# Lookups ahead of the transposes in a recommendation tower, and a first tile looked up in raw fp32 tables

### Which function is being tuned?

```python
# 26 tables of 1,000 to 125,000 rows x 128, ids (2048, 26), 2048 samples, all fp32
e = jnp.stack([tbl_f[ids[:, f]] for f in range(26)], axis=1)          # (2048, 26, 128)
combined = jnp.concatenate([r_dense_features[:, None, :], e], axis=1) # (2048, 27, 128)
inter = jnp.einsum('bnd,bmd->bnm', combined, combined)[:, TRIU_I, TRIU_J]   # 351 pairs
z = jnp.concatenate([r_dense_features, inter, r_dense_features], axis=1)    # (2048, 607)
h = jnp.maximum(z @ W_top1 + b_top1, 0.0)      # 512
h = jnp.maximum(h @ W_top2 + b_top2, 0.0)      # 256
y = h @ W_top3                                 # (2048, 1)
```

### What does the change do?

In each half the order becomes: first two lookups, a transpose group, (a layer), two more lookups, and then the other four transpose groups, with the layers between; ScalarE copies in the same order. In pair 0 the tables "A" load first and are looked up first. The lookups in "B" for tile 0 alone (`i` = -1) come after two transpose groups, with the raw fp32 tables in one product for each chunk in place of two fp32r products with the split tables. The tables' temporary homes are changed to fit, VectorE and ScalarE split the "B" tables later, and the weights load after those lookups. TensorE runs 18 products of the identity with itself, into PSUM that nobody reads, before the first lookups. The last pair no longer has an order of its own. The bookkeeping of semaphores and one-hot buffers (`turn`, `half_before`, `next_two`) follows the new order and is cut here.

```diff
@@ -63,7 +63,8 @@
     MAXC = max(LC)
-    HOME = ("early", "gout", "gout", "gout", "featT", "featT", "featT", "early")
+    NB = NL - NA
+    HOME = ("featT", "featT", "featT", "gout", "gout", "gout", "early", "early")
@@ -82,20 +83,20 @@
         return out
-    USES = (("T", 0, 0), ("A", 0), ("T", 0, 1), ("T", 0, 2), ("T", 0, 3), ("A", 1), ("T", 0, 4),
-            ("T", 1, 0), ("B", 0), ("T", 1, 1), ("T", 1, 2), ("T", 1, 3), ("B", 1), ("T", 1, 4))
-    LAST_USES = USES[:11] + (("B", 1), ("T", 1, 3), ("T", 1, 4))
-    PRO = 2
+    USES = (("A", 0), ("T", 0, 0), ("A", 1), ("T", 0, 1), ("T", 0, 2), ("T", 0, 3), ("T", 0, 4),
+            ("B", 0), ("T", 1, 0), ("B", 1), ("T", 1, 1), ("T", 1, 2), ("T", 1, 3), ("T", 1, 4))
+    FIRST_USES = (("A", 0), ("T", 0, 0), ("A", 1), ("T", 0, 1), ("B", 0, -1), ("T", 0, 2), ("B", 1, -1), ("T", 0, 3),
+                  ("T", 0, 4)) + USES[7:]
     STEADY = len(USES)
+    PRO = len(FIRST_USES) - STEADY
     assert PRO % 2 == 0 and STEADY % 2 == 0
     def place(use, i):
-        if isinstance(i, int) and i < 0:
+        if isinstance(i, int) and i <= 0:
+            p = FIRST_USES.index(use + (-1,) if i else use)
+            return p % 2, p
+        p = USES.index(use)
         return p % 2, PRO + STEADY * i + p
...
@@ -348,14 +353,14 @@
             load_idx(0, 0)
             load_dense(0, 0)
             sp.dma_start(ids_all[:], ids.rearrange("(p t) f -> p t f", t=TILES)).then_inc(s_ids, 16)
-            for x in range(NA, NL):
+            for x in range(NL):
                 load_table(x)
-            load_idx(0, 1)
-            load_dense(0, 1)
-            for x in range(NA):
-                load_table(x)
+                if x == 1:
+                    load_idx(0, 1)
+                    load_dense(0, 1)
             for x in IN_EARLY:
                 sp.wait_ge(s_tab_l[x], 1)
+                sp.wait_ge(s_half, half(x, -1, HALF - 1) + 1)
             sp.dma_start(w_raw[0:ZP, 0:ZC, :], W1p).then_inc(s_w1, 16)
@@ -478,9 +483,6 @@
                 nc.vector.tensor_tensor(w1_l[:, ZC, :].bitcast(fp32r), w_raw[:, ZC, :], w1_h[:, ZC, :],
                                         ALU.subtract).then_inc(s_w1_l, 1)
-            for x in range(NA, NL):
-                one_hots(x, -1)
-                table_rest(x)
             for x in (0, 1):
                 one_hots(x, 0)
                 table_rest(x)
@@ -491,17 +493,26 @@
                     one_hots(x, i)
                     if first:
                         table_rest(x)
-                for x in (4, 5):
-                    one_hots(x, i)
+                if first:
+                    for x in range(NA, NL):
+                        one_hots(x, -1)
+                    for x in range(NA, NL):
+                        table_rest(x)
+                    for x in IN_GOUT:
+                        dve.wait_ge(s_tab_l[x], 1)
+                one_hots(4, i)
+                if not first:
+                    one_hots(5, i)
                 for u in (0, 2):
                     gram(i, 0, u)
                 if first:
-                    sum_weights()
+                    one_hots(5, i)
                 if from_pair(i, 1):
                     split_pairs(i - 1)
                 for x in (6, 7):
                     one_hots(x, i)
                 if first:
+                    sum_weights()
                     split_weights()
                 if not final(i):
                     for x in (0, 1):
@@ -602,30 +613,38 @@
-            for x in range(NA, NL):
+            for x in IN_FEATT:
                 round_table(x)
-            for k in range(2):
-                looked_up(("B", k), -1)
-            for x in range(NA):
-                round_table(x)
             def pair(i):
+                first = static(i) and i == 0
                 if from_pair(i, 1):
                     act.wait_ge(s_zd_l, i)
                     act.wait_ge(s_gram, 2 * UNITS * i)
-                transposes(0, 0, i)
-                if static(i) and i == 0:
+                if first:
                     for x in IN_FEATT:
                         act.wait_ge(s_tab_l[x], 1)
                 looked_up(("A", 0), i)
+                if first:
+                    round_table(3)
+                transposes(0, 0, i)
+                if first:
+                    round_table(4)
+                looked_up(("A", 1), i)
                 transposes(0, 1, i)
+                if first:
+                    round_table(5)
+                    looked_up(("B", 0), -1)
                 transposes(0, 2, i)
-                transposes(0, 3, i)
-                looked_up(("A", 1), i)
-                transposes(0, 4, i)
                 if from_pair(i, 2):
                     relu2(i - 2)
-                if static(i) and i == 0:
+                if first:
+                    round_table(6)
+                    round_table(7)
+                    looked_up(("B", 1), -1)
+                transposes(0, 3, i)
+                transposes(0, 4, i)
+                if first:
                     for x in IN_GOUT:
                         act.wait_ge(s_tab_l[x], 1)
                 for u in (1, 3):
@@ -634,38 +653,33 @@
                     split_pairs(i - 1)
                 if from_pair(i, 2):
                     take_y(i - 2)
-                if static(i) and i == 0:
+                looked_up(("B", 0), i)
+                transposes(1, 0, i)
+                if from_pair(i, 1):
+                    relu1(i - 1, 0)
+                looked_up(("B", 1), i)
+                transposes(1, 1, i)
+                if from_pair(i, 1):
+                    relu1(i - 1, 1)
+                transposes(1, 2, i)
+                if first:
                     round_weights()
                     act.wait_ge(s_w2, 64)
-                transposes(1, 0, i)
-                looked_up(("B", 0), i)
-                transposes(1, 1, i)
-                transposes(1, 2, i)
-                if from_pair(i, 1):
-                    relu1(i - 1, 0)
+                transposes(1, 3, i)
                 if final(i):
-                    looked_up(("B", 1), i)
-                    relu1(i - 1, 1)
-                    transposes(1, 3, i)
                     split_dense(i)
                     split_pairs(i, 0)
-                    transposes(1, 4, i)
-                    for u in (1, 3):
-                        gram(i, 1, u)
+                transposes(1, 4, i)
+                if not final(i):
+                    split_dense(i)
+                for u in (1, 3):
+                    gram(i, 1, u)
+                if final(i):
                     act.wait_ge(s_gram_v, 2 * TILES)
                     act.wait_ge(s_gram_a, 2 * TILES)
                     act.wait_ge(s_zld[1], 64 * (PAIRS - 1))
                     for j in range(LANES // 2, LANES):
                         store_lane(act, 1, j)
-                else:
-                    transposes(1, 3, i)
-                    looked_up(("B", 1), i)
-                    transposes(1, 4, i)
-                    if from_pair(i, 1):
-                        relu1(i - 1, 1)
...
@@ -681,9 +695,15 @@
         @block.tensor
         def _(pe):
+            pe.wait_ge(s_ident, 1)
             pe.wait_ge(s_ident16, 1)
             pe.wait_ge(s_blank, 1)
-            pe.wait_ge(s_ids16, NL)
...
@@ -698,20 +718,26 @@
             def lookup(x, i, bank):
                 out = ps_t[:, bank, (x % 2) * 2 * P:(x % 2) * 2 * P + width(x, i)]
-                if static(i) and i == (-1 if x >= NA else 0):
+                plain = static(i) and i < 0
+                if plain:
+                    pe.wait_ge(s_table[x], 32)
+                    products = (raw[x].rearrange("p (c d) -> p c d", d=D),)
+                else:
+                    products = [t[:, FIRST[x]:FIRST[x] + LC[x], :].bitcast(fp32r) for t in (tab_h, tab_l)]
+                if static(i) and i == 0:
                     pe.wait_ge(s_tab_h[x], 1)
                     pe.wait_ge(s_tab_l[x], 1)
                 for e in range(HALF):
                     if e and x % 2 == 0 and not (final(i) and x + 2 >= NL):
-                        spread_ids((x + 2) % NL, i + (x + 2) // NL)
+                        spread_ids(*next_two(x, i))
                     pe.wait_ge(s_onehot, half(x, i, e) + 1)
                     c = LC[x] // HALF
                     for k in range(c):
-                        for part in (tab_h, tab_l):
-                            last = nc.tensor.matmul(out, part[:, FIRST[x] + e * c + k, :].bitcast(fp32r),
-                                                    onehot[:, buffer(x, e), k, 0:width(x, i)].bitcast(fp32r),
-                                                    start=(e == 0 and k == 0 and part is tab_h),
-                                                    stop=(e == HALF - 1 and k == c - 1 and part is tab_l))
+                        hot = onehot[:, buffer(x, e), k, 0:width(x, i)]
+                        for n, part in enumerate(products):
```

(100 more changed lines are left out.)

### Where does the old version spend its time?

The page is one execution under the profiler, slowest core; times in us unless marked ns, Lnnn a source line. Parts: engine busy times, 40 slices in busy tenths (PEclk is TensorE's granted clock), DMA queues, the critical chain, the costliest instruction groups (busy, mean ns, idle before and its releaser), DMA issues.

```text
span 403.6 us, 10594 instructions
## 1 busy us (share of the span) xinstructions
PE 347.0 (86%) x4244; PEld 328.5 (81%) x4244; DVE 200.3 (50%) x218; ACT 187.6 (46%) x292; POOL 279.7 (69%) x296
## 2 busy tenths in 40 slices
PE   1978888888969898797989799997989798899797
PEld 1977777788959898696979698897979697799696
DVE  5757696655435655461555546462455455240200
ACT  3254454445544545353545435553546455353342
POOL 6778777777777777777777777777777777774000
PEclk9999999899999999998999989998999999899899
DMA  7956253433342424242252524242242424242030
GB/s 210 267 140 189 57 111 71 98 79 86 73 101 63 101 63 89 78 89 71 59 107 63 107 63 89 78 89 72 59 106 63 103 60 92 68 91 58 7 52 1
DMA packets 70856, 35.55 MB, mean 88 GB/s; under 512 B 56549, under 2 KB 64853, under 8 KB 70834
## 3 DMA queue, kind: packets, MB, share of 16 engines
q1 hardware_dynamic: 60142, 16.15, 19.0%
q0 software_dynamic: 9216, 18.89, 18.2%
q10 hardware_dynamic: 1476, 0.19, 0.4%
HBM read 29.22 MB, written 5.98 MB: 87 GB/s over the span
## 4 chain that ended last, share of the span: by engine, by line
POOL 62%; issue 22%; PE 13%; ACT 1%; DMA 1%; POOLq 0%
POOL emb L403 62%; PE ps_t L711 3%; PE ps_g L745 2%; PE ps_m L772 1%; PE ps_m L784 1%; PE ps_t L772 1%; PE ps_m L793 1%; PE ps_t L731 1%; PE ps_g L849 1%; PE ps_t L849 1%; DMA emb<-in_tbl_dram,idx 1%; PE ps_g L784 0%; ACT featT L534 0%; DMA idx<-in_ids_dram 0%; PE ps_g L860 0%
## 5 line engine op out<-in xcount | busy, mean ns | idle before, releaser
L403 POOL DMA_INDIRECT emb<-in_tbl_dram,idx x288 | 278.8, 968 | 89.1 <-issue 87.5
L437 DVE TENSOR_TENSOR onehot<-ps_id,row 125x1024 fp32r<-125x1024 f32 (+3 forms) x136 | 153.6, 1187 | 102.9 <-PE ps_id L694 98.9
L711 PE MATMUL ps_t<-onehot,tab_h 125*128 125x256 f32 (+1 forms) x562 | 155.0, 310 | 6.6 <-DVE tab_l L448 5.5
L711 PE MATMUL ps_t<-onehot,tab_l 125*128 125x256 f32 (+1 forms) x562 | 148.8, 299 | 0.0
L711 PEld LDWEIGHTS ps_t<-onehot,tab_h 125*128 125x128 f32 x562 | 117.8, 210 | 8.0 <-issue 6.1
L711 PEld LDWEIGHTS ps_t<-onehot,tab_l 125*128 125x128 f32 x562 | 117.9, 210 | 0.0
L534 ACT COPY featT<-ps_t 128x512 f32<-128x512 f32 (+1 forms) x96 | 91.5, 1014 | 37.5 <-PE ps_t L731 36.5
L542 ACT COPY featT<-ps_t 128x256 f32<-128x256 f32 x64 | 38.4, 711 | 112.6 <-PE ps_t L711 112.6
L731 PE MATMUL ps_t<-ident,emb 128*128 128x128 f32 x304 | 49.5, 285 | 33.5 <-DMA emb<-in_tbl_dram,idx 27.1
L731 PEld LDWEIGHTS ps_t<-ident,emb 128*128 128x128 f32 x304 | 34.8, 145 | 41.0 <-issue 27.4
L745 PEld LDWEIGHTS ps_g<-featT 128*54 128x54 f32 x2048 | 55.1, 132 | 13.2 <-ACT featT L534 9.3
(11 more groups left out here) (65 smaller groups left out, 171.7 us busy)
## 6 DMA issues: line engine op xcount, KB each, us to landing
gram_dram<-gout SPq DMA_DIRECT2D x62, 91.1 KB
emb<-in_tbl_dram,idx POOLq DMA_INDIRECT x288, 2.5
z_raw<-gram_dram SPq DMA_DIRECT2D x32, 58.5 KB
gout<-in_tbl_dram SPq DMA_DIRECT2D x3, 448.0 KB
emb<-in_r_dense_features_dram SPq DMA_DIRECT2D x16, 64.0 KB, 1.9
featT<-in_tbl_dram SPq DMA_DIRECT2D x2, 448.0 KB
early<-in_tbl_dram SPq DMA_DIRECT2D x2, 448.0 KB
z_raw<-gram_dram SPq DMA_DIRECT2D x16, 52.0 KB
```

The costliest lines, as they stand in the source:

```text
L403: pool.indirect_dma_start(emb[:, b, k, x, :], None, tables[n - 1][:, :], bass.IndirectOffsetOnAxis(ap=idx[:, b, n - 1:n], axis=0),).then_i ...
L437: nc.vector.tensor_tensor(onehot[:, buffer(x, e), 0:c, 0:w].bitcast(fp32r), numbers, mine, ALU.is_equal).then_inc(s_onehot, 1)
L711: last = nc.tensor.matmul(out, part[:, FIRST[x] + e * c + k, :].bitcast(fp32r), onehot[:, buffer(x, e), k, 0:width(x, i)].bitcast(fp32r), ...
```

### How long did it take before?

| | before |
|---|---|
| time, median of 3 (range) | 404.12 us (403.68 to 404.49) |
| the profiled execution | 405.45 us, its span 403.6 us |
| busy in the span | TensorE 347.0 us, GpSimd 279.7, VectorE 200.3, ScalarE 187.6 |
| TensorE's mean granted clock | 0.969 |
| 288 gathers: busy, mean, idle before them | 278.8 us, 968 ns, 89.1 us (87.5 of it "issue") |
| chain that ended last | GpSimd's gathers 62%, issue 22%, TensorE 13% |
| moved by DMA | 35.55 MB, mean 88 GB/s |

### Faster or slower?

Change in run time: +1.1%.

The changed kernel takes 408.49 us (median of 4 runs, 407.45 to 411.05), beside 404.31 us for the kernel before: a ratio of 1.011 with a 95% interval of 1.0067 to 1.0152. It is slower by 4.2 us; I had forecast 400.8 us, faster by 3.3.

What follows compares the result with a forecast made beforehand. It took GpSimd's gather issue to bound the kernel: with the final products at 372.7, 3.3 us earlier, and the 27.6 us behind them unchanged, 404.1 less 3.3 gave 400.8 us, range 399.0 to 403.7.

Steps and rivals of the forecast that it cites:

- GpSimd's gathers bound the kernel, and nothing in the change touches their pace: Whole kernel: 288 gathers, almost all issued 1.25 us apart, bound it; GpSimd waits for nobody, idling at most 0.3 us at once.
- The 27.6 us from the final interaction products to the end are unchanged: End of the kernel: from the start of the final interaction products to the span's end, still 27.6 us.
- The final products start at 372.7, 3.3 us earlier: Last pair: the final interaction products start at 372.7 instead of 376.02, soon after the last gather lands.
- 371.3 and 0.5 and 0.8: Before the final products: last gather's data land at about 371.3, then a transpose of 0.5 and a copy of 0.8 us.
- 350.1: Last pair: tile 0's products start near 350.1, after its last gather lands near 348.7, a transpose group and a copy.
- TensorE's idle time is filled when the lookups go first: Last pair: lookups first fill TensorE's idle time, such as 2.17 us for a gather and 2.94 us behind ScalarE.
- The strongest case for slower: First tiles: transposes behind both lookup sets free tile 0's buffer 8 us late, shifting later gathers; about 409 us; slower 0.10.
- The start is off the path: Prologue: raw-table and identity products lie off the path; GpSimd needs tile 0's buffer back only after 36 gathers, 45 us.

### Why was the prediction wrong?

The change made the kernel slower, 404.31 to 408.49 us (ratio 1.011, 1.0067 to 1.0152), and the main cause is TensorE's clock in the last 30 us. Between the last layer product and the final interaction products the new order leaves TensorE nothing but transposes, in two short sets. It idles 1.1 us behind the first and 2.2 us behind the second, the granted clock falls to 0.50 from 378 to 384 us and again from 394 to 398, and 30.4 us pass from the start of the final interaction products to the end; with the clock full it is 26.4. The 4.0 us are 2.35 in the interaction products (5.95 against 3.60 us) and 1.6 in layer 2 (3.51 against 1.89). With nothing but 9 products that nobody reads put into the idle time, the changed kernel took 404.86 us, level with the kernel before (ratio 1.0007, 0.9975 to 1.0039).

The clock is not all of the difference between the two profiles, 5.6 us. The kernel before also lost 1.2 us to it (4.78 against 3.60), so its share there is 2.8 us; the other 2.8 are a later start of the final products, and that start moved by as much between profiles of kernels with the same order. And the clock is not why the forecast gain of 3.3 us failed to come: with the clock full the changed kernel was level and not faster.

- **"GpSimd's gathers bound the kernel, and nothing in the change touches their pace"**: right on the pace. The last gather was issued at 369.58, 368.64 before. Over the other kernels it moved from 368.07 to 370.91 whatever was done, so up to 3 us of any difference between the starts in two single profiles are worth little.
- **"The 27.6 us from the final interaction products to the end are unchanged"**: the step that failed and made the kernel slower instead of level. They became 30.4 us, and I had treated the stretch as fixed work when the row for 4.78 us of interaction products, beside 3.60 for the same products one tile earlier, already showed that its start was run at a lowered clock. I read 2.94 us of idle time ahead of it as time to be won, and did not ask what it does to the clock.
- **"The final products start at 372.7, 3.3 us earlier"**: the step that failed and took away the gain. They started at 378.8 in the profile, and at 375.2 to 377.6 in the other kernels with the change's order of transposes and layers. (The forecast's own terms, 371.3 and 0.5 and 0.8, add up to 372.6.) Two terms were too small. Behind the last layer product I counted one transpose and one copy, 1.3 us; ScalarE's queue there holds a relu of 0.84, copies of 2.07, splits of 0.91 and a copy of 0.83, 4.7 us in all to the start of the products. And the products of tile 0, the first tile of the last pair, started at 355.1, not at 350.1. A pair takes TensorE and ScalarE 44.4 us in this order, against about 45 for the gathers, so a delay is made good slowly; which delay it was, from pair 0 or from a half-rate stretch, is argued and not shown. With the layers' products put between the last transpose groups, and two of ScalarE's relus behind the copies that they stood ahead of, the two starts were 349.7 and 372.9, as predicted, and the rest of the span was 26.4 us, in one of the fastest executions (401.12 us). Over ten the time was 403.34 us (ratio 0.9966, 0.9926 to 1.0005), level with the kernel before, so most of the forecast gain did not come there either.
- **"TensorE's idle time is filled when the lookups go first"**: the waits for gathers went (27.1 us before), and waits for ScalarE's copies came in their place (28.8 us ahead of the interaction products, 14.1 ahead of the transposes). Three transpose groups in a row, 0.5 us each, meet ScalarE's copies of about 1.0 us a group through two PSUM banks.
- **The strongest case for slower** was a GpSimd held up by a late buffer, at 409 us. The time came close to it for another reason; GpSimd never waited. The clock was not among the cases at all.
- **"The start is off the path"**: right as far as it can be told. With the old order back in pairs 1 to 7 and the new start kept, the kernel took 404.42 us (ratio 0.9987, 0.9945 to 1.003): the raw tables, the new load order and the identity products at the start bring and cost nothing that can be measured. The first interaction products start 6.6 us earlier (38.0 for 44.6) and GpSimd, which sets the pace, has no use for it. The new start alone is thus not what made the kernel slower. The new order is: put into pairs 1 to 7 of the kernel before, with its old start, it took 406.87 us (ratio 1.005, 1.0016 to 1.0084), and again 30.4 us to the end, though the final products started earlier (375.2) than in the kernel before (376.0).

What stays open. How much the later start of the final products costs by itself: the last interaction products of pair 0 ended 3 us later than before (69.5, 66.5 before), because ScalarE rounded the first layer's weights later. With the weights rounded early that delay was gone (62.9), and the time was 407.71 us (ratio 1.0051, 1.0012 to 1.0091), an interval that overlaps the change's and leaves room for a gain of 1 or 2 us. With the old order behind the new start the pair ended later still (70.8), and the kernel was level with the one before. What brings the second fall of the clock, which is 1.6 of the 4.0 us. What the kernel before would gain from unread products. And in how many of the timed executions the clock fell at the end: their mean granted clocks are known (0.953 to 0.961 in all five of the changed kernel, 0.962 to 0.981 in the twelve with the idle time filled), the places of the falls only in the profiled ones. The identity products at the start were not tried alone.

### What carries over to other kernels?

Treat the stretch behind an idle gap of TensorE as priced by the clock: compare the same instruction group there and elsewhere (3.60 against 4.78 or 5.95 us here), and ask what the new order does to the last gaps ahead of a dense, serial end. Ask where the clock falls and not how often: the new order behind the old start had a higher mean clock than the kernel before (0.972 and 0.965) and was slower by 0.5%. Spread the moves of PSUM among matmuls that don't need them: here a group of transposes cost ScalarE twice what it cost TensorE (1.0 and 0.5 us), and the wait fell ahead of the interaction products. When a feeder sets the pace, check how far the follower's own period lies under it, since that difference is all it can catch up with.

### What did the runs show of the hardware?

- Behind two idle gaps of 1.1 and 2.2 us, with 0.55 us of transposes between them, the granted clock fell to 0.50, in each of the three profiles with the change's order and unfilled gaps at the end. With the gaps filled by 9 products it stayed at 1.00 there in both profiles of such kernels; with gaps of 0.6 and 1.7 us, in the kernel with the layers between, it also did. One gap of 2.9 us had two outcomes: in the kernel before the clock fell for part of the interaction products (4.78 us), and with the old order behind the new start it did not (2.95 us of idle time, 3.60 us of products).
- After the fall and a recovery of some 10 us at full clock it went down a second time in the same three profiles (0.64 and 0.50 from 394 to 398 us in the changed kernel), though TensorE was busy all the while; layer 2's products took 3.51 us there and 1.89 at full rate. Neither fall needs the other: in the kernel before a first fall came alone, and where the first was filled the second was absent in one profile and there in the other (0.84 and 0.73 from 388 to 396). Its cause is not known.
- GpSimd's indirect gathers of 128 rows kept a pace of about 1.25 us from issue to issue (0.94 us of work and a gap of 0.30), whatever was done to TensorE: from the third pair on, 36 of them took 44.9 to 45.8 us in all eight profiles.
